# Paired 64-row projections and reordered small jobs in an attention block on TensorE

**Trace summary.** The page is one execution under the profiler, slowest core; times in us unless marked ns, Lnnn a source line. Parts: engine busy times, 40 slices in busy tenths (PEclk is TensorE's granted clock), DMA queues, the critical chain, the costliest instruction groups (busy, mean ns, idle before and its releaser), DMA issues.

```text
span 2573.7 us, 36048 instructions
## 1 busy us (share of the span) xinstructions
PE 2363.8 (92%) x13182; PEld 1383.6 (54%) x13182; DVE 1626.4 (63%) x2803; ACT 1264.1 (49%) x1787; POOL 1832.7 (71%) x1350
## 2 busy tenths in 40 slices
PE   7799999999999999999999999999987988888988
PEld 4444454545454454545445454544445776766766
DVE  4656666575666656575666657565765666766664
ACT  1244444444444444444444444444445666666775
POOL 2476777778677777878677777867665767767777
PEclk7899999999999999999999999999999999999999
DMA  1000000000000000000000000000200000000000
GB/s 56 5 9 1 13 1 13 1 13 1 13 8 6 13 1 13 1 13 1 13 13 1 13 1 13 1 9 5 66 13 17 26 13 25 17 21 25 13 21 21
DMA packets 59418, 34.20 MB, mean 13 GB/s; under 512 B 4022, under 2 KB 58340, under 8 KB 58988
## 3 DMA queue, kind: packets, MB, share of 16 engines
q1 hardware_dynamic: 57452, 30.55, 4.2%
q10 hardware_dynamic: 1792, 1.36, 0.2%
HBM read 23.51 MB, written 8.39 MB: 12 GB/s over the span
## 4 chain that ended last, share of the span: by engine, by line
PE 55%; DVE 19%; POOL 11%; issue 8%; ACT 6%; DVEq 0%; DMA 0%; POOLq 0%; ACTq 0%; SPq 0%
PE ps_out L1287 11%; DVE neg_max L892 8%; PE ps_pair L1269 5%; PE ps_pair L1246 4%; ACT probs L665 4%; PE ps_pair L1275 3%; PE ps_pair L1271 3%; PE ps_pair L1273 3%; POOL probs_sum L572 3%; POOL gated_lo L590 3%; PE ps_prep L1230 2%; DVE x_norm L835 2%; PE ps_prep L1223 2%; PE ps_sum L1299 2%; POOL o_lo L582 2%
## 5 line engine op out<-in xcount | busy, mean ns | idle before, releaser
L892 DVE TENSOR_REDUCE neg_max<-ps_pair 128x2 f32<-128x1024 f32 x512 | 601.3, 1217 | 175.2 <-PE ps_pair L1246 175.2
L665 ACT ACTIVATE probs<-ps_pair 128x1024 f32<-128x1024 f32 x512 | 502.3, 1027 | 215.6 <-PE ps_pair L1275 213.4
L590 POOL TENSOR_TENSOR gated_lo<-gated,gated_hi 128x512 fp32r<-128x512 f32 x320 | 412.2, 1303 | 181.5 <-ACT gated_hi L720 180.4
L1287 PE MATMUL ps_out<-probs,v_sb 128*64 128x512 f32 x2048 | 497.2, 606 | 0.0
L572 POOL TENSOR_TENSOR probs_sum<-probs_sum,probs 128x1024 f32<-128x1024 f32 x128 | 304.6, 2380 | 214.4 <-ACT probs L665 214.4
L568 POOL TENSOR_TENSOR probs_sum<-probs 128x1024 f32<-128x1024 f32 x128 | 304.5, 2379 | 200.2 <-ACT probs L665 198.3
L575 POOL TENSOR_TENSOR probs_sum<-probs_sum,probs 128x1024 f32<-128x1024 f32 x128 | 302.8, 2366 | 18.9 <-POOL probs_sum L572 0.9
L862 DVE TENSOR_TENSOR rope_c<-ps_prep,cos_sb 128x256 f32<-128x256 f32 (+1 forms) x180 | 108.5, 603 | 255.6 <-PE ps_prep L1225 255.4
L710 ACT ACTIVATE hidden<-ps_pair,bias_cols 128x512 f32<-128x512 f32 x256 | 176.1, 688 | 146.8 <-PE ps_pair L1370 146.6
L675 ACT ACTIVATE o_t<-ps_out 128x512 f32<-128x512 f32 x128 | 76.4, 597 | 343.6 <-PE ps_out L1287 343.6
L1287 PEld LDWEIGHTS ps_out<-probs,v_sb 128*64 128x64 f32 x2048 | 124.6, 136 | 223.8 <-issue 223.8
(11 more groups left out here) (197 smaller groups left out, 4392.0 us busy)
## 6 DMA issues: line engine op xcount, KB each, us to landing
x_in<-in_L_attn_x_dram SPq DMA_DIRECT2D x16, 256.0 KB, 3.2
x_again<-in_L_attn_x_dram SPq DMA_DIRECT2D x16, 256.0 KB, 3.5
x_after_attention<-y_t SPq DMA_DIRECT2D x16, 256.0 KB, 2.4
x_in<-x_after_attention SPq DMA_DIRECT2D x16, 256.0 KB, 2.9
xe_again<-x_after_attention SPq DMA_DIRECT2D x16, 256.0 KB, 3.2
out_dram<-out_sb SPq DMA_DIRECT2D x16, 256.0 KB, 2.3
sel_raw<-const_sel_dram SPq DMA_DIRECT2D x1, 1024.0 KB, 7.6
spread_raw<-const_spread_dram SPq DMA_DIRECT2D x1, 1024.0 KB, 7.1
```

The source lines that it names most:

```text
L590: nc.gpsimd.tensor_tensor(gated_lo[:, g % SPLITS, :], gated[:, g % GATED, :], gated_hi[:, g % SPLITS, :].bitcast(F32), ALU.subtract).then_ ...
L665: nc.scalar.activation(probs[:, s % 4, :, :], ps_pair[s % 2][:], ACT.Exp).then_inc(exp_done, 1)
L892: nc.vector.reduce_max(neg_max[:, group % 2, qt, pair % GP:P:HD], ps_pair[i][:], AX_X, negate=True).then_inc(max_done, 1)
L1287: last = mm(ps_out[HD * j:HD * j + HD, :], v_sb[b % 2][:, kt, kv * HD:(kv + 1) * HD], probs[:, s % 4, j, :], start=(kt == 0), stop=(kt == ...
```

**Timings so far.**

| | before |
|---|---|
| median of 3 executions | 2577.43 us (2575.82 to 2578.37) |
| profiled execution: time, span in the profile | 2575.82 us, 2573.7 us |
| TensorE matmuls (PE), busy | 2363.8 us, 92% of the span |
| weight loads (PEld) | 1383.6 us, 54% |
| VectorE (DVE) | 1626.4 us, 63% |
| ScalarE (ACT) | 1264.1 us, 49% |
| GpSimd (POOL) | 1832.7 us, 71% |
| granted TensorE clock, mean | 0.984 of full speed |
| chain of work that ended last | PE 55%, DVE 19%, POOL 11%, issue 8%, ACT 6% |

**Reference program.**

```python
def attention(x):                       # B=16, S=512, H=128
    q, k, v = (x @ W.T + x @ A.T @ Bm.T * 2.0 for each of Wq, Wk, Wv)   # 1024 + 256 + 256 columns
    q, k = rope(q, cos, sin), rope(k, cos, sin)
    attn = softmax(q @ k.T / 8)         # 16 heads, 4 query heads share a key head
    out = attn @ v
    return out @ Wo.T + out @ oA.T @ oB.T * 2.0

x = x + layernorm(attention(layernorm(x)))
x = x + layernorm(experts(layernorm(x)))   # router, top 8 of 64, shared experts
```

**Modification.** In the periods 6, 8, 9, 10, 12 and 13 of every batch but the first and the last, both projections are due. Each of their six 128-row products is cut into two of 64 rows; one of the input projection and one of the output projection, on opposite halves of the rows, are issued together. Three such couples stand in front of the plain scores, the other three behind them, with the halves exchanged. The waits of both projections stand in front of the first couple. In these periods the rotary products come between the two maxima on VectorE. The transposition that was due in the place in front of the value products of a period 3 modulo 4 moves into the period before it, after its value products, and the transposition of the maxima takes the opposite way. The remainder of the output (`out_low`) moves from the beginning of a period to the end of the one before it, and the reciprocal of the row sums from the end of period 0 to the beginning of period 1.

```diff
@@ -268,6 +268,7 @@
     o_high = sem("o_high")
     o_low = sem("o_low")
     projected = sem("projected")
+    half_projected = sem("half_projected")
     y_copied = sem("y_copied")
     post_stat = sem("post_stat")
     post_rstd = sem("post_rstd")
@@ -328,14 +329,14 @@
 
 
     PROJ_AT = [r for r in range(PERIODS - 1) if r % 4 != 3]
-    TURN_AT = [((r + 1, 3), (r + 2, 2), (r + 1, 3))[r % 4] for r in PROJ_AT[:-1]] + [(PERIODS, 3)]
+    TURN_AT = [(r + 1, 3) for r in PROJ_AT[:-1]] + [(PERIODS, 3)]
     assert len(PROJ_AT) == PROJ
     first_jobs = [("x", 0), ("proj", 0)]
     for n in range(PROJ):
         if n + 1 < PROJ:
             first_jobs.append(("proj", n + 1))
         first_jobs.append(("turn", n))
-    prep_jobs = {(4 * g - 2, 3): ("max", g, 0) for g in range(1, ALL // 4)}
+    prep_jobs = {(4 * g - 1, 2): ("max", g, 0) for g in range(1, ALL // 4)}
     for c in range(1, NB):
         first = (c - 1) * PERIODS
         prep_jobs[first - 1, 3] = ("x", c, 0)
@@ -369,6 +370,11 @@
     O_SPLIT = 5
     O_PROJ = 6
     Y_COPY, Y_NORMED = 14, 15
+
+    BOTH = [r for r in PROJ_AT if O_PROJ <= r < O_PROJ + PAIRS]
+
+    def joint(b, r):
+        return 0 < b < NB - 1 and r in BOTH
 
     def spread_at(r, side):
 
@@ -593,8 +599,6 @@
         def slot(b):
             for r in range(PERIODS):
                 t = b * PERIODS + r
-                if b > 0 and O_PROJ <= r < O_PROJ + PAIRS:
-                    out_low(b - 1, r - O_PROJ)
                 if r == X_NORM and b + 2 < NB:
                     rstd_of(0, Batch(b + 2), prep_stat, prep_rstd, prep_chain, b + 3)
                 if r == Y_NORMED and b > 0:
@@ -605,6 +609,8 @@
                 kind, c, n = job_at(t, 1)
                 if kind == "proj":
                     rotate(c, n)
+                if b > 0 and O_SPLIT <= r < O_SPLIT + PAIRS:
+                    out_low(b - 1, r - O_SPLIT)
 
         def experts_slot(b, left=0, first=False):
             for c in range(CHUNKS):
@@ -732,15 +738,13 @@
                     stack_hi(c, n)
                 if kind == "x" and t > 0:
                     x_hi(c)
-                if kind == "max":
-                    copy_max(c)
                 if b > 0 and r == Y_COPY:
                     copy_y(b - 1)
                 exp(2 * t)
                 exp(2 * t + 1)
                 kind, c, n = job_at(t, 2)
-                if kind == "turn":
-                    stack_hi(c, n)
+                if kind == "max":
+                    copy_max(c)
                 if last and r == A_BIAS:
                     act.wait_ge(set_pe2, 1)
                     nc.scalar.activation(bias_cols[:], ps_prep[:, 0:CHUNKS + ES], ACT.Copy).then_inc(set_act2, 1)
@@ -1078,6 +1082,8 @@
                     stack_lo(c, n)
                 if kind == "x" and t > 0:
                     x_lo(c)
+                if b > 0 and r == INV_HI:
+                    inverse(b - 1)
                 if r == Y_NORMED and b > 0:
                     y_stats(b - 1)
                 if last and r == A_SHIFT:
@@ -1085,16 +1091,14 @@
                 if b > 0 and spread_at(r, 1) is not None:
                     scale_out(b - 1, spread_at(r, 1))
                 kind, c, n = job_at(t, 1)
-                if kind == "proj":
+                if kind == "proj" and not joint(b, r):
                     rope_products(c, n)
                 if t + AHEAD < ALL:
                     maxima(2 * (t + AHEAD))
+                if joint(b, r):
+                    rope_products(c, n)
+                if t + AHEAD < ALL:
                     maxima(2 * (t + AHEAD) + 1)
-                kind, c, n = job_at(t, 2)
-                if kind == "turn":
-                    stack_lo(c, n)
-                if b > 0 and r == 0:
-                    inverse(b - 1)
                 if b > 0 and r == INV_HI:
                     inverse_lo(b - 1)
                 if r == X_STATS and b + 2 < NB:
@@ -1325,6 +1329,39 @@
             mm(ps_post[:], wo_lo[:, pair, :], o_hi[:, n % 2, :], start=False, stop=False)
             mm(ps_post[:], wo_hi[:, pair, :], o_lo[:, n % 2, :], start=False, stop=(pair == PAIRS - 1)).then_inc(projected, 1)
 
+        def project_halves(t, second):
+
+            kind, c, n = job_at(t, 1)
+            a, r = t // PERIODS - 1, t % PERIODS
+            pair = r - O_PROJ
+            at = a * PAIRS + pair
+            (tt, col), bank = tile_and_columns(n), prep_bank(c, (kind, n))
+            tokens, cols = slice(tt * P, tt * P + P), slice(col * 512, col * 512 + 512)
+            rows_in, rows_out = slice(0, HD), slice(HD, P)
+            if second:
+                rows_in, rows_out = rows_out, rows_in
+                pe.wait_ge(half_projected, 2 * (a * len(BOTH) + BOTH.index(r) + 1))
+            else:
+                wait_prep_free(t, 1)
+                if pair == 0:
+                    pe.wait_ge(scaled, at + PAIRS)
+                else:
+                    pe.wait_ge(projected, at)
+                pe.wait_ge(o_low, at + 1)
+            inward = [(xt_hi, wqkv_hi), (xt_hi, wqkv_lo), (xt_lo, wqkv_hi)]
+            outward = [(wo_hi, o_hi), (wo_lo, o_hi), (wo_hi, o_lo)]
+            for term, ((xt, w), (wo, o)) in enumerate(zip(inward, outward)):
+                begin, end = not second and term == 0, second and term == 2
+                last_in = mm(bank, xt[rows_in, tokens], w[rows_in, cols], start=begin, stop=end)
+                last_out = mm(ps_post[:], wo[rows_out, pair, :], o[rows_out, at % 2, :], start=begin and pair == 0,
+                              stop=end and pair == PAIRS - 1)
+            if second:
+                last_in.then_inc(prep_pe, 1)
+                last_out.then_inc(projected, 1)
+            else:
+                last_in.then_inc(half_projected, 1)
+                last_out.then_inc(half_projected, 1)
+
         def turn_y(a):
             pe.wait_ge(y_copied, a + 1)
             for t in range(TT):
@@ -1424,12 +1461,17 @@
                     spread_inverse(b - 1, spread_at(r, 1))
                 if b == NB - 1:
                     ahead(r, 1)
-                prepare(t, 1)
-                if b > 0 and O_PROJ <= r < O_PROJ + PAIRS:
-                    project(b - 1, r - O_PROJ)
+                if joint(b, r):
+                    project_halves(t, False)
+                else:
+                    prepare(t, 1)
+                    if b > 0 and O_PROJ <= r < O_PROJ + PAIRS:
+                        project(b - 1, r - O_PROJ)
                 if t + AHEAD < ALL:
                     scores(2 * (t + AHEAD))
                     scores(2 * (t + AHEAD) + 1)
+                if joint(b, r):
+                    project_halves(t, True)
                 prepare(t, 2)
                 if t > 0:
                     attend(t - 1)
```

**Forecast.** TensorE was taken to set the pace of attention. Exchanged transpositions' gain less the halves' loss gave about 1.2 us times 15, or 15 to 18 us, shaded to 14 for knock-on waits: 2563 us, range 2543 to 2585.

**After the run.** The kernel needs nearly the same time, 0.4% less.

The kernel after takes 2567.45 us (median of 6, 2565.5 to 2568.95) against 2577.64 us before (median of 6): 10.2 us less, a ratio of 0.996 with a 95% interval of 0.9947 to 0.9973. The profiled execution took 2567.23 us.

What follows compares the result with a forecast made beforehand.

Steps and rivals of the forecast that it cites:

- the changes between 64 and 128 rows: TensorE, periods with halves: only the last row-count change remains, saving about 0.4 us in each of 84 periods, 34 us.
- a new wait for the exponentials: Plain scores reuse banks the exponentials read; with three couples in front instead of six, about 0.4 to 0.5 us of waiting.
- the remainder of the output comes too late in periods 6 and 10: Input projection no longer fills TensorE's time before the output remainder arrives; 0.4 us lost in each of these two periods.
- the periods with halves lose about 1 us a batch: Sum for the periods where both projections are issued as couples: saving minus new waits, a loss of about 1 us a batch.
- the forecast's way to a slower kernel: GpSimd, with rotary sums later, delivers every remainder late: 0.4 us more in 84 periods, 2595 us; slower had chance 0.17.
- 1.2 plus 1.0 us: Gain a batch from the exchanged transpositions on TensorE: waits for the preceding transposition's copy and for the maxima go.
- The 1.2: TensorE's 0.30 us wait in period 7 for the preceding transposition's copy goes, four times a batch.
- The 1.0 for the maxima: The 8.0 us TensorE waited for maxima in about eight batches go, 1.0 us a batch.
- Remainder moved: Moving the output remainder changes nothing, since on GpSimd it stays between the same sums.

**Why the prediction was right on the time, and where its sum was wrong.**

**The main cause.** The kernel became 10.2 us faster, 2577.64 to 2567.45 us, because the reciprocal on VectorE and two kinds of transpositions on TensorE moved to other places, which took away waits of TensorE (37.6 us in its list of waits before), and in spite of the paired halves. With the halves and the order of VectorE that belongs to them undone the kernel took 2549.99 us: they cost 17.5 us. With the reciprocal alone put back to the end of period 0 it took 2583.32 us: that move gives 15.9 us. From before to the kernel without halves it is 27.7 us, so 11.8 are left for the exchanged transpositions by themselves, if the two moves do not help each other. That is a remainder and no run of its own; the periods agree with it, for the exchange shortened four of them by 1.73 us a batch and lengthened one by 1.07, which is 9.2 us in 14 batches, and in the first batch, which has neither halves nor the reciprocal, periods 2, 6, 10 and 14 together became 2.3 us shorter. With halves in place the exchange is worth more: with the transpositions alone put back the kernel took 2592.12 us, 24.7 more, because the halves, with the rotary products between the maxima, would otherwise lengthen periods 6 and 10 by another 0.85 us a batch, 12 us in 14 batches.

**Halves: mechanism and net right, the terms too large.** The prediction was that the halves save the changes between 64 and 128 rows, that a new wait for the exponentials takes this back, that the remainder of the output comes too late in periods 6 and 10, and that the periods with halves lose about 1 us a batch. Measured were 1.25 us. Periods 6 and 10 lost 0.45 and 0.50 (0.4 each forecast), and TensorE's wait for the remainder in front of the halves is 33.8 us in 28 places, two in each of 14 batches. In the other four periods with halves no such wait shows, so the forecast's way to a slower kernel, every remainder late, did not come about. The saving was forecast at 0.4 us in a period, though two of three changes that cost 0.52 us together are 0.35; with exponentials over half the columns, so that the wait went, it was 0.21 to 0.34 us in the four periods where that was tried, 0.28 on average. The wait for the exponentials was forecast at 0.4 to 0.5 us, though the forecast's own times, 1.47 and 1.15 us after the last transposed score, differ by 0.32. The plain scores of period 8 take 0.89 us instead of 0.48, 0.41 more.

**Reciprocal: the term that was missing.** The prediction named neither this move nor a price for it. The reciprocal takes 1.75 us and stood on VectorE in front of the copy that frees the shared bank for the input projection of period 1; TensorE waited 14.4 us for that copy, in 15 places, 14 of them in period 1. With the reciprocal behind the copy that wait is gone but for 0.2 us in one place, and period 1 fell from 7.35 to 6.34 us.

**Transpositions: mis-sized.** The step was a gain of "1.2 plus 1.0 us" a batch, 15 times: one wait for the copy of the transposition before, and one for the maxima. The 1.2 took one wait of 0.30 us in period 7 for all four periods 3 modulo 4. The list of waits of before has 28 such places (7.1 us), two in each of 14 batches, in periods 7 and 11; periods 3 and 15 did not change at all (0.00 and 0.01 us). The 1.0 for the maxima held: periods 2 and 14 fell by 0.47 and 0.62 us. Those four periods gave 1.73 us. What failed besides is that nothing was to be given back: period 0 grew by 1.07 us. The moved transposition's copy stands in front of the output's statistics on VectorE, and the wait that had let VectorE catch up in period 14 is gone, so the statistics, the root on GpSimd, the sums behind it and VectorE's residual sum (output plus input) all come later against TensorE. The residual sum then needs 2.85 us instead of 1.12, and the first projection of period 0 waits 1.21 us for the copy behind it. With the statistics taken first the kernel took 2559.38 us, and period 0 lost only 0.50 us; the order of the copy is thus one half, the lost slack the other.

**Remainder moved: right.** The prediction was that it changes nothing, because it stays between the same sums. The traces show GpSimd's 1350 instructions in the same order before and after; no run undid this move by itself.

So a forecast of 2563 us met 2567 us by errors that cancel, which is luck: the 15.9 us of the reciprocal were left out, and the exchange, about 12 us by itself, was put at 2.2 us times 15 batches, 33 us. Of the large terms only the net of the halves, 15 us lost against 17.5 measured, came out as reasoned.

**What to carry to other kernels.**

Before an order of work is changed so that more of it can run side by side, ask what each piece waited for at its old place: the six full products in front of the scores were the time in which the exponentials and the remainder became ready, and three couples with all waits ahead of them no longer gave that time. A wait shown once in a timeline is to be counted in the list of waits before it is multiplied. And a long instruction of an engine with idle time can still be dear, where it stands in front of the short copy that frees a shared bank.

**What the runs showed of the hardware.**

Couples of 64-row products from two different matrix products, with different PSUM targets, start within 0.04 us of each other and follow each other after 0.23 to 0.27 us in period 8, as fast as single 128-row products (0.23 us). Three changes between 64 and 128 rows stretched nine starts from 2.07 us, at 0.23 each, to 2.59 us before; the Trainium skill, "TensorEngine Tiling (Array Packing)", Key Properties, says that changing the tiling mode drains TensorE. The trace agrees as far as it goes: starts beside a change came 0.32 to 0.34 us after the one ahead of them, though it does not show a drain as such. Sparing two of the three changes was worth 0.28 us a period here, on average over four periods.

VectorE's sum of two SBUF operands (128x512) took 1.1, 2.24 or 2.85 us, and each time ended 0.54 to 0.56 us after GpSimd's concurrent sum. The Trainium skill, "SBUF — State Buffer", Who interferes with whom, says that such a VectorE instruction gets its second input through a read interface shared with GpSimd, contends with a GpSimd instruction that reads SBUF, and that whichever was issued first blocks the other. GpSimd's sum started first in all three kernels, and all 14 batches of each agree; that the shared interface is what holds VectorE was not tested by itself.
